# DLRM tower on one core: four late tables, uneven product sets, and a new order of the engines' work

## The chip, the cores and the metric

The kernel runs on one core of one Trainium2 chip. The metric is the device time of one execution in microseconds.

## The reference

For 512 samples, 26 embedding tables give one row of 128 words each, picked by an id per sample and table. Together with a dense row they are 27 fields. The 351 products of two different fields go, with the dense row before and behind them, through three layers:

```python
e = jnp.stack([tbl_0[ids[:, 0]], ..., tbl_25[ids[:, 25]]], axis=1)
combined = jnp.concatenate([dense[:, None, :], e], axis=1)          # 512 x 27 x 128
inter = jnp.einsum('bfd,bgd->bfg', combined, combined)
z = jnp.concatenate([dense, inter[:, iu, ju]], axis=1)              # iu, ju: triu_indices(27, k=1)
h = jnp.concatenate([z, dense], axis=1)                             # 512 x 607
h = jnp.maximum(h @ W_top1 + b_top1, 0.0)                           # 512 wide
h = jnp.maximum(h @ W_top2 + b_top2, 0.0)                           # 256 wide
y = h @ W_top3                                                      # 1 wide
```

## The kernel before, in words

The batch is cut into four tiles (t = 0 to 3) of 128 samples. CT holds all fields of all samples with the 128 words on the partitions. A field gets there in one of two ways.

**Gathered.** GpSimd issues an indirect DMA per table and tile (L309) that puts 128 rows into `rows`, TensorE transposes them in six groups per tile (`transposes`, L364) into the two pT banks, and VectorE or ScalarE copies a group to CT (groups 0, 2, 4 by VectorE, 1, 3, 5 by ScalarE). A group waits until the group two before it has been copied. The tables are in the list GROUPS.

**Looked up.** The seven small tables of ONEHOT are loaded whole (`load_table`, L250, 125 partitions, four slots) and never gathered. TensorE spreads the ids over 125 partitions (L373, L376); VectorE compares them with the row numbers (L822, two comparisons per table), ScalarE does the last two blocks (L600, L605); ScalarE casts the table to its high part (`high_part`, L582) and VectorE subtracts that to get the low part (`low_part`, L805, in four pieces); TensorE multiplies both parts by the one-hot matrix (`look_up`, L386, 8 high and 8 low matmuls), and ScalarE copies the result to CT. Tables are numbered here by the order of their loads, 0 to 6. The tables of LATE (fields 12, 21, 22; loads 7 to 9) are gathered for tiles 0 and 1 and looked up for tiles 2 and 3 (`spread_late_ids` L407, `late_one_hot` L837, `look_up_late` L417 with 10 + 10 matmuls, `late_rows_found`).

**Per tile**, `products(t)` (L437, 128 matmuls in four sets, one PSUM bank each) computes the pair products of four samples at a time. For each set ScalarE copies the base columns to MG (`base_columns`, L582), and VectorE merges the others in (`merge`, L753). When all four sets are merged, 16 pieces are moved from MG to Z (`move`): by VectorE (L744, L740) and ScalarE (L582). Then `layer1` (two dense matmuls, L443, and eight with Z, L450, for each of four blocks), `hidden1` (L783, L643), `layer2` (L469), `hidden2` (L789, L648), `layer3` (L477) and `result` (L794). In the last tile a part of the pieces is moved after half of the sets. `fill` (L459) issues matmuls whose result nobody uses.

Every engine runs a fixed list written out by hand, and semaphores order them. SP issues the loads: ids, tables 0 to 3, then a table 4, 5, 6 each followed by a third of the 60 copies that bring the pair weights into w1z (L259, L261), then table 7, the two loads of w1x, tables 8 and 9, w2, b1, b2, w3. A load into a reused slot waits for the low part of the table that was there. VectorE adds the two halves of w1x (L858) ahead of layer 1.

## Time and profile before

| | us |
|---|---|
| median of 3 executions | 115.28 (115.11 to 115.86) |
| the profiled execution | 114.2 |
| its span, first to last instruction | 112.4 |
| TensorE busy in it | 101.3 |
| VectorE, ScalarE, GpSimd busy | 78.7, 69.0, 71.0 |

The span begins with the first instruction; all times of rows are counted from there. The busy time of TensorE is modelled from the ends of pipelined matmuls, so a busy TensorE is not one at its peak. A bracket behind a row gives the idle time of the engine in front of it and what ended it.

### The profile page before, as it was taken

How to read it: one execution, taken by the hardware profiler on the slowest of the kernel's cores; microseconds unless marked ns; L12 is line 12 of the kernel's file. 1: busy time of each engine (PE TensorE's matmuls, PEld its weight loads, DVE VectorE, ACT ScalarE, POOL GpSimd, SP SyncE). 2: the span in 40 equal slices, each digit the busy share in tenths (PEclk: the TensorE clock that was granted, in tenths of full speed). 3: DMA queues.
4: the chain of work that ended last, by engine and by line, in shares of the span. 5: the costliest groups of instructions: out<-in, count | busy, mean ns of one | idle time of the engine just before them, and what ended most of it. 6: DMA issues, size and time to landing. Idle time of an engine off the chain costs nothing.

```text
span 112.4 us, 2688 instructions
## 1 busy us (share of the span) xinstructions
PE 101.3 (90%) x1045; PEld 86.4 (77%) x1045; DVE 78.7 (70%) x149; ACT 69.0 (61%) x126; POOL 71.0 (63%) x82
## 2 busy tenths in 40 slices
PE   3968999999999999974998998999699898899993
PEld 3726866868677887954998987999699796798991
DVE  4798999899999975559778489985348524079211
ACT  7498988969998953079994372066338605257021
POOL 4577677777777787777777677767776774000000
DMA  3999999987648999994221212121221221000000
GB/s 48 228 242 232 214 198 188 183 194 181 171 71 220 227 195 227 201 253 91 80 63 47 51 48 70 47 53 47 69 54 47 47 69 48 6 0 6 0 0 1
DMA packets 7275, 12.40 MB, mean 110 GB/s; under 512 B 3292, under 2 KB 4316, under 8 KB 7251
## 3 DMA queue, kind: packets, MB, share of 16 engines
q1 hardware_dynamic: 5023, 7.65, 31.3%
q0 software_dynamic: 2240, 4.59, 17.3%
q8 instruction: 8, 0.13, 0.5%
q14 instruction: 4, 0.03, 0.1%
HBM read 12.23 MB, written 0.00 MB: 109 GB/s over the span
## 4 chain that ended last, share of the span: by engine, by line
PE 40%; SPq 17%; DMA 16%; DVE 11%; ACT 8%; issue 6%; POOL 1%; POOLq 0%; DVEq 0%; ACTq 0%
DMA tab<-in_tbl_dram 13%; PE pS L450 12%; PE pS L437 9%; SPq L259 8%; SPq L261 7%; PE pS L417 5%; DVE Z L744 4%; PE pT L364 3%; PE pS L443 3%; DVE MG L753 3%; DVE low L805 3%; DMA rows<-in_tbl_dram,ids_sb 2%; PE pT L482 2%; SPq L250 2%; ACT high L582 2%
## 5 line engine op out<-in xcount | busy, mean ns | idle before, releaser
L309 POOL DMA_INDIRECT rows<-in_tbl_dram,ids_sb x70 | 69.6, 994 | 22.3 <-issue 19.8
L822 DVE TENSOR_TENSOR onehot<-row_f,pS 125x1536 fp32r<-125x1536 f32 x14 | 23.8, 1741 | 0.6 <-PE pS L373 0.6
L437 PE MATMUL pS<-CT 128*64 128x54 f32 x512 | 15.8, 222 | 1.6 <-ACT CT L582 1.6
L437 PEld LDWEIGHTS pS<-CT 128*64 128x64 f32 x512 | 15.3, 138 | 2.3 <-ACT CT L582 1.5
L386 PE MATMUL pS<-onehot,high 125*128 125x512 f32 x56 | 16.4, 439 | 0.6 <-ACT high L582 0.6
L582 ACT COPY CT<-pT 128x512 f32<-128x512 f32 (+2 forms) x12 | 10.9, 906 | 8.6 <-PE pT L364 8.6
L805 DVE TENSOR_TENSOR low<-tab,high 125x256 fp32r<-125x256 f32 (+1 forms) x40 | 15.0, 433 | 0.4 <-ACT high L582 0.4
L450 PE MATMUL pS<-Z,w1z 128*128 128x128 f32 x112 | 15.0, 277 | 0.2 <-ACT Z L582 0.2
L386 PE MATMUL pS<-onehot,low 125*128 125x512 f32 x56 | 14.2, 395 | 0.0
L753 DVE COPY_PREDICATED MG<-mask,pS 128x208 f32<-128x208 int32 x16 | 5.9, 390 | 11.6 <-ACT MG L582 11.6
L450 PEld LDWEIGHTS pS<-Z,w1z 128*128 128x128 f32 x112 | 13.6, 192 | 0.5 <-DVE Z L740 0.3
L386 PEld LDWEIGHTS pS<-onehot,high 125*128 125x128 f32 x56 | 11.0, 208 | 3.6 <-ACT high L582 1.0
L582 ACT CAST high<-tab 125x1024 fp32r<-125x1024 f32 (+1 forms) x10 | 11.2, 1119 | 4.0 <-DMA tab<-in_tbl_dram 4.0
L740 DVE COPY CT<-pT 128x384 f32<-128x384 f32 (+3 forms) x12 | 9.3, 772 | 6.1 <-PE pT L364 6.1
L582 ACT COPY CT<-pS 128x512 f32<-128x512 f32 (+3 forms) x11 | 9.4, 876 | 5.9 <-PE pS L386 4.1
L386 PEld LDWEIGHTS pS<-onehot,low 125*128 125x128 f32 x56 | 10.7, 190 | 2.6
L364 PE MATMUL pT<-ident,rows 128*128 128x128 f32 x70 | 11.1, 279 | 0.8 <-DMA rows<-in_tbl_dram,ids_sb 0.8
L582 ACT COPY Z<-MG 27x128 f32<-27x128 f32 (+1 forms) x37 | 10.2, 276 | 2.6 <-DVE MG L753 2.1
L582 ACT COPY MG<-pS 128x224 f32<-128x224 f32 x16 | 5.2, 349 | 8.7 <-PE pS L437 8.0
L364 PEld LDWEIGHTS pT<-ident,rows 128*128 128x128 f32 x70 | 7.9, 141 | 3.2 <-issue 1.7
L837 DVE TENSOR_TENSOR onehot<-row_f,pS 125x1280 fp32r<-125x1280 f32 x6 | 8.6, 1481 | 2.2 <-PE pS L407 2.2
L600 ACT ACTIVATE away<-pS,row_f 125x512 f32<-125x512 f32 x14 | 8.8, 683 | 1.4 <-PE pS L376 1.4
(57 smaller groups left out, 110.5 us busy)
## 6 DMA issues: line engine op xcount, KB each, us to landing
tab<-in_tbl_dram SPq DMA_DIRECT2D x7, 480.0 KB
tab<-in_tbl_dram SPq DMA_DIRECT2D x3, 600.0 KB
rows<-in_tbl_dram,ids_sb POOLq DMA_INDIRECT x70, 3.7
w1x<-in_W_top_dram SPq DMA_DIRECT2D x2, 256.0 KB, 11.4
w_sb<-in_W_top_dram SPq DMA_DIRECT2D x1, 512.0 KB, 19.6
w1z<-in_W_top_dram SPq DMA_DIRECT2D x14, 26.0 KB
dense_sb<-in_r_dense_output_dram SPq DMA_DIRECT2D x1, 256.0 KB, 4.6
w1z<-in_W_top_dram SPq DMA_DIRECT2D x16, 4.0 KB
```

Of the source, the lines that this page charges most:

```text
L259: sp.dma_start(w1z[p0:p0 + parts, k, :], src).then_inc(wz_in, 16)
L309: pool.indirect_dma_start(out=rows[t % 2][:, PLACE[f], :], out_offset=None, in_=tables[f - 1][:, :], in_offset=bass.IndirectOffsetOnAxis(a ...
L364: last = nc.tensor.transpose(pT[i % 2][:, n, :], rows[t % 2][:, PLACE[f], :], ident[:, :])
L386: last = nc.tensor.matmul(pF[i % 2], part[:, i % 2, k * DIM:(k + 1) * DIM], onehot[:, i % 2, k, :], start=(part is high and k == 0), stop= ...
L437: last = nc.tensor.matmul(gram_bank(t, r)[HALF * h:HALF * (h + 1), :, :, q], both.rearrange("p c f -> p (c f)"), both[:, :, 0:FIELDS], sta ...
L450: last = nc.tensor.matmul(layer1_block(t, m), w1z[:, k, m * P:(m + 1) * P], Z[t % 2][:, :, k, :], start=False, stop=(k == KZ - 1))
L582: return nc.scalar.copy(dst, src)
L600: last = nc.scalar.activation(away[:, a, :], pJ[i % 2][0:PT, :], ACT.Abs, bias=rows_of(i)[:, k:k + 1], scale=-1.0)
L740: return nc.vector.tensor_copy(dst, src)
L753: nc.vector.copy_predicated(merged_columns(t, r, SHIFT), keep, gram_bank(t, r)[:, :, 0:SHIFT, :]).then_inc(merged, 1)
L805: last = nc.vector.tensor_tensor(low[:, i % 2, cols], tab[:, i % TABS, cols], high[:, i % 2, cols].bitcast(fp32), ALU.subtract)
L822: nc.vector.tensor_tensor(onehot[:, i % 2, ks, :], rows_of(i)[:, ks, None].to_broadcast(shape), pI[i % 2][0:PT, None, :].to_broadcast(shap ...
```

## The change

Field 17 becomes the fourth late table (gathered in tiles 0 and 1 only; 1250 rows), and the late tables' places in PSUM change. Table 7 is loaded in front of the last third of the pair weights and is cast and subtracted ahead of the first products; table 9 and the new table 10 are loaded behind the small weights. The four product sets have 9, 9, 9 and 5 quads of samples in place of 8 each. Layers 2 and 3 of tiles 0 and 1 write into banks of the products, and the wait of layer 1 for the result row goes. In the seven first look-ups, half of the subtractions stand between the two comparisons. The second look-up moves ahead of products 1, the orders of the three engines change as shown, one fill goes and half of layer 2 takes the place of another. The diff, in places cut to its core:

```diff
@@ -20,11 +20,11 @@
-LATE = [12, 21, 22]
+LATE = [12, 21, 22, 17]
-ROWS = {1: 1000, 12: 1250, 13: 1000, 18: 1000, 20: 1000, 21: 1250, 22: 1250, 23: 1000, 24: 1000, 26: 1000}
+ROWS = {1: 1000, 12: 1250, 13: 1000, 17: 1250, 18: 1000, 20: 1000, 21: 1250, 22: 1250, 23: 1000, 24: 1000, 26: 1000}
@@ -36,8 +36,8 @@
-LATE_IDS = ((4, 0), (0, 0), (0, 1))
-LATE_FOUND = ((5, 0), (1, 0), (2, 0))
+LATE_IDS = ((4, 0), (1, 0), (0, 0), (0, 1))
+LATE_FOUND = ((5, 0), (0, 0), (1, 0), (0, 0))
@@ -56,17 +56,19 @@
-SETS = 4
-PER_SET = PQ // SETS
+SET_BOUNDS = (0, 9, 18, 27, PQ)
+SETS = len(SET_BOUNDS) - 1
+PER_SET = max(b - a for a, b in zip(SET_BOUNDS, SET_BOUNDS[1:]))
-ACT_MOVES = (12, 8, 8)
+ACT_MOVES = (10, 8, 8)
-EARLY_MOVES = (6, 2)
+EARLY_MOVES = (3, 1)
@@ -170,11 +172,16 @@
             return pS[:, bank, half * LATE_BATCH:(half + 1) * LATE_BATCH]
         def layer2_block(t, m):
-            return pS[:, (3, 0)[m], 0:P] if t == TILES - 1 else pH[m][:, 2, :]
+            if t == TILES - 2:
+                return pH[m][:, 2, :]
+            return pS[:, (3, 0)[m] if t == TILES - 1 else 1 + m, 0:P]
         def layer3_row(t):
-            return pS[0:1, 3, P:2 * P] if t == TILES - 1 else pY
+            if t == TILES - 2:
+                return pY
+            return pS[0:1, 3, P:2 * P] if t == TILES - 1 else pS[0:1, 3, 0:P]
         def layer1_block(t, m):
             if t == TILES - 1:
@@ -270,17 +277,19 @@
             each = -(-len(pieces) // (NOH - TABS))
             for i in range(TABS, NOH):
                 load_table(i)
+                if i == NOH - 1:
+                    load_table(NOH)
                 load_pairs(pieces[(i - TABS) * each:(i - TABS + 1) * each])
-            load_table(NOH)
             sp.dma_start(w1x[:, 0, :], w1[0:DIM, :]).then_inc(wx_in, 16)
             sp.dma_start(w1x[:, 1, :], w1[DIM + PAIRS:2 * DIM + PAIRS, :]).then_inc(wx_in, 16)
             load_table(NOH + 1)
-            load_table(NOH + 2)
             sp.dma_start(w2_sb[:, :, :], w2.rearrange("(m p) n -> p m n", p=P)).then_inc(w2_in, 16)
             with nc.allow_non_contiguous_dma(reason="a few hundred bias and weight words"):
                 sp.dma_start(b1_sb[:, :], b1.rearrange("(m p) -> p m", p=P)).then_inc(small_in, 16)
                 sp.dma_start(b2_sb[:, :], b2.rearrange("(m p) -> p m", p=P)).then_inc(small_in, 16)
                 sp.dma_start(w3_sb[:, :], w3.rearrange("(m p) o -> p (m o)", p=P)).then_inc(small_in, 16)
+            load_table(NOH + 2)
+            load_table(NOH + 3)
             sp.wait_ge(y_ready, TILES)
             sp.dma_start(out.rearrange("b o -> o b"), y[:, :]).then_inc(out_done, 16)
             sp.wait_ge(out_done, 16)
@@ -316,13 +325,13 @@
         def gram_bank(t, r):
-            return pG[(SETS * t + r + 1) % GRAM_BANKS]
+            return pG[(SETS * t + r + 1) % GRAM_BANKS][:, :, :, 0:SET_BOUNDS[r + 1] - SET_BOUNDS[r]]
         def merged_columns(t, r, n):
-            return MG[t % 2][:, :, 0:n, r * PER_SET:(r + 1) * PER_SET]
+            return MG[t % 2][:, :, 0:n, of_sets(r, r)]
         def of_sets(first, last):
-            return slice(first * PER_SET, (last + 1) * PER_SET)
+            return slice(SET_BOUNDS[first], SET_BOUNDS[last + 1])
         def move_merged(copy, moves, t, samples):
@@ -400,6 +409,9 @@
+                elif j == 1:
+                    pe.wait_ge(merged, 1)
@@ -407,9 +419,15 @@
-            def look_up_late(j):
+            def look_up_late(j, between=()):
+                if j == 1:
+                    pe.wait_ge(merged, SETS)
+                elif j == 2:
+                    pe.wait_ge(h2_dve, 1)
                 def found_by(part, ks):
@@ -420,6 +438,8 @@
+                for t, g in between:
+                    transposes(t, g)
@@ -427,12 +447,21 @@
+                if t >= 2 and r == 2:
+                    pe.wait_ge(y_ready, t - 1)
-                for q in range(PER_SET):
+                if n == 2 * GRAM_BANKS - 1:
+                    pe.wait_ge(late_ready, 2)
+                if n == 3 * GRAM_BANKS - 1:
+                    pe.wait_ge(late_ready, NL + 1)
+                for q in range(SET_BOUNDS[r + 1] - SET_BOUNDS[r]):
-                        first = t * P + QUADS * (r * PER_SET + q) + PAIR * h
+                        first = t * P + QUADS * (SET_BOUNDS[r] + q) + PAIR * h
@@ -458,12 +487,15 @@
-            def layer2(t):
-                if t < TILES - 1:
+            def layer2(t, parts=(0, 2)):
+                if t < TILES - 2:
+                    pe.wait_ge(merged, SETS * (t + 1) + 2)
+                elif t == TILES - 2:
-                for k0, ready in ((0, h1_dve), (2, h1_act)):
-                    pe.wait_ge(ready, t + 1)
+                for k0 in parts:
+                    pe.wait_ge(h1_act if k0 else h1_dve, t + 1)
@@ -472,6 +504,9 @@
             def layer3(t):
+                if t < TILES - 2:
+                    pe.wait_ge(merged, SETS * (t + 1) + 3)
@@ -508,8 +543,6 @@
             def layer1(t, ms=range(M1)):
-                if t:
-                    pe.wait_ge(y_ready, t)
@@ -520,52 +553,53 @@
             products(0)
             transposes(1, 0)
             transposes(1, 1)
+            spread_late_ids(1)
             look_up_late(0)
             transposes(1, 2)
             pe.wait_ge(wz_in, 16 * len(pieces))
             pe.wait_ge(w1s_ready, 1)
             layer1(0, (0, 1))
-            transposes(1, 3)
             pe.wait_ge(late_ready, 1)
             layer1(0, (2, 3))
+            transposes(1, 3)
             transposes(1, 4)
             transposes(1, 5)
-            fill(3, SETS)
+            look_up_late(1)
             products(1)
             pe.wait_ge(w2_in, 16)
             pe.wait_ge(small_in, 16 * SMALL)
             layer2(0)
             transposes(2, 0)
-            layer3(0)
-            spread_late_ids(1)
             spread_late_ids(2)
+            spread_late_ids(3)
             layer1(1)
             transposes(2, 1)
-            look_up_late(1)
+            look_up_late(2)
             transposes(2, 2)
             transposes(2, 3)
-            look_up_late(2)
             transposes(2, 4)
-            transposes(2, 5)
+            look_up_late(3, [(2, 5)])
+            layer3(0)
             pe.wait_ge(late_ready, NL)
             products(2)
             layer2(1)
             transposes(3, 0)
             transposes(3, 1)
+            layer1(2)
             layer3(1)
-            layer1(2)
             transposes(3, 2)
             transposes(3, 3)
             fill(3, 3 * SETS)
             transposes(3, 4)
-            fill(2, 3 * SETS)
+            layer2(2, (0,))
             transposes(3, 5)
             fill(2, 3 * SETS)
             t = TILES - 1
             products(t)
-            layer2(t - 1)
+            layer2(t - 1, (2,))
             pe.wait_ge(merged, SETS * t + 2)
             for m in range(M1):
@@ -665,7 +699,13 @@
             def late_rows_found(j):
                 act.wait_ge(found_ps, NOH + j + 1)
-                copy(all_columns(LATE[j], EARLY), by_quadrant(late_found(j))).then_inc(late_ready, 1)
+                if j < NL - 1:
+                    copy(all_columns(LATE[j], EARLY), by_quadrant(late_found(j))).then_inc(late_ready, 1)
+                else:
+                    for t in range(TILES - EARLY):
+                        copy(all_columns(LATE[j], EARLY)[:, t:t + 1, :, :], by_quadrant(late_found(j))[:, t:t + 1, :, :]
+                             ).then_inc(late_ready, 1)
             for i in range(NOH):
                 if i == 0:
@@ -684,11 +724,11 @@
                 for g in FIRST_GROUPS.get(i, ()):
                     if BY_ACT[g]:
                         group(0, g)
+            high_part(NOH)
             act.wait_ge(found_ps, NOH)
             f, row = ONEHOT[NOH - 1], pF[(NOH - 1) % 2]
             copy(all_columns(f)[:, 0:1, :, :], by_quadrant(row)[:, 0:1, :, :]).then_inc(found_ready, 1)
             copy(all_columns(f)[:, 1:TILES, :, :], by_quadrant(row)[:, 1:TILES, :, :]).then_inc(found_ready, 1)
-            high_part(NOH)
             def groups(t, gs):
                 for g in gs:
@@ -699,36 +739,37 @@
                 base_columns(0, r)
             act.wait_ge(z_zero, 2)
             move(0)
+            late_rows_found(0)
             groups(1, (0, 1))
-            late_rows_found(0)
             high_part(NOH + 1)
             groups(1, (2, 3))
             high_part(NOH + 2)
+            hidden1(0)
             groups(1, (4, 5))
-            hidden1(0)
+            late_rows_found(1)
             for r in range(SETS):
                 base_columns(1, r)
-            move(1, 0, 2)
+            move(1)
             hidden2(0)
-            move(1, 1, 2)
+            high_part(NOH + 3)
             groups(2, (0, 1))
             hidden1(1)
-            late_rows_found(1)
+            late_rows_found(2)
             groups(2, (2, 3))
-            late_rows_found(2)
             groups(2, (4, 5))
+            late_rows_found(3)
             for r in range(SETS):
                 base_columns(2, r)
-            move(2, 0, 2)
+            move(2)
             hidden2(1)
-            move(2, 1, 2)
             groups(3, (0, 1))
             hidden1(2)
             groups(3, (2, 3, 4, 5))
-            for r in range(SETS - 1):
+            for r in range(SETS - 2):
                 base_columns(3, r)
             move_last_early(LAST_MOVES[1][:EARLY_MOVES[1]])
-            base_columns(3, SETS - 1)
+            for r in range(SETS - 2, SETS):
+                base_columns(3, r)
             move_last()
             hidden2(2)
             hidden1(3)
@@ -749,7 +790,7 @@
             def merge(t, r):
-                keep = mask[:, None, :, None].to_broadcast([P, PAIR, SHIFT, PER_SET])
+                keep = mask[:, None, :, None].to_broadcast([P, PAIR, SHIFT, SET_BOUNDS[r + 1] - SET_BOUNDS[r]])
             def move(t, part=0, parts=1):
@@ -796,15 +837,16 @@
             def pad(t):
-            def low_part(i):
+            def low_part(i, parts=range(LOW_PARTS)):
-                for part in range(LOW_PARTS):
+                for part in parts:
-                last.then_inc(low_ready, 1)
+                if parts[-1] == LOW_PARTS - 1:
+                    last.then_inc(low_ready, 1)
@@ -817,19 +859,20 @@
-                for ks in (slice(0, FIRST_PART), slice(FIRST_PART, KT[i] - KA)):
+                for half, ks in enumerate((slice(0, FIRST_PART), slice(FIRST_PART, KT[i] - KA))):
-                low_part(i)
+                    low_part(i, range(half * LOW_PARTS // 2, (half + 1) * LOW_PARTS // 2))
             def late_one_hot(j):
-                dve.wait_ge(spread_late, NL if j else 1)
+                dve.wait_ge(spread_late, NL if j >= 2 else j + 1)
@@ -850,47 +893,46 @@
                     if not BY_ACT[g]:
                         group(t, g)
+            low_part(NOH)
             late_one_hot(0)
             for r in range(SETS):
                 merge(0, r)
-            low_part(NOH)
             dve.wait_ge(wx_in, 32)
             nc.vector.tensor_tensor(w1s[:, :], w1x[:, 0, :], w1x[:, 1, :], ALU.add).then_inc(w1s_ready, 1)
+            move(0)
             groups(1, (0, 1))
-            move(0)
+            late_one_hot(1)
             groups(1, (2, 3))
+            low_part(NOH + 1)
             hidden1(0)
-            low_part(NOH + 1)
             groups(1, (4, 5))
             low_part(NOH + 2)
             for r in range(SETS):
                 merge(1, r)
-            move(1, 0, 2)
+            move(1)
             hidden2(0)
-            move(1, 1, 2)
-            result(0)
             groups(2, (0,))
-            late_one_hot(1)
             late_one_hot(2)
+            late_one_hot(3)
             hidden1(1)
+            low_part(NOH + 3)
             groups(2, (2, 3))
             pad(2)
             groups(2, (4, 5))
+            result(0)
             pad(3)
             for r in range(SETS):
                 merge(2, r)
-            move(2, 0, 2)
+            move(2)
             hidden2(1)
-            move(2, 1, 2)
-            result(1)
             groups(3, (0, 1))
             hidden1(2)
+            result(1)
             groups(3, (2, 3, 4, 5))
             merge(3, 0)
             merge(3, 1)
-            move_last_early(LAST_MOVES[0][:4])
+            move_last_early(LAST_MOVES[0][:EARLY_MOVES[0]])
             merge(3, 2)
-            move_last_early(LAST_MOVES[0][4:EARLY_MOVES[0]])
             merge(3, 3)
             move_last()
             hidden2(2)
```

## Rows read from the trace of the kernel before

**Rows 1.** The page: the span, and its group of GpSimd's gathers (columns as its part 5).
```profile
span 112.4 us, 2688 instructions
...
L309 POOL DMA_INDIRECT rows<-in_tbl_dram,ids_sb x70 | 69.6, 994 | 22.3 <-issue 19.8
```

**Rows 2.** GpSimd in order of time: start, duration, line, operation, idle before and releaser.
```profile
54.39 0.94 POOL L309 DMA_INDIRECT rows<-in_tbl_dram,ids_sb  x1 [0.30 <-PE pT L364]
...
93.30 0.94 POOL L309 DMA_INDIRECT rows<-in_tbl_dram,ids_sb  x1 [0.30 <-PE pT L364]
```

**Rows 3.** TensorE in order of time, the last tile.
```profile
95.86 0.33 PE L364 MATMUL pT<-ident,rows 128*128 128x128 f32 x1 [0.47 <-DMA rows<-in_tbl_dram,ids_sb]
...
96.86 3.94 PE L437 MATMUL pS<-CT 128*64 128x54 f32 x128 [0.22 <-ACT CT L582]
...
103.86 1.13 PE L450 MATMUL pS<-Z,w1z 128*128 128x128 f32 x8 [0.18 <-ACT Z L582]
```

**Rows 4.** VectorE in order of time, tables 0 and 6.
```profile
5.18 3.42 DVE L822 TENSOR_TENSOR onehot<-row_f,pS 125x1536 fp32r<-125x1536 f32 x2 [0.63 <-PE pS L373]
8.99 1.43 DVE L805 TENSOR_TENSOR low<-tab,high 125x256 fp32r<-125x256 f32 x4 [0.39 <-ACT high L582]
...
35.89 3.40 DVE L822 TENSOR_TENSOR onehot<-row_f,pS 125x1536 fp32r<-125x1536 f32 x2
```

**Rows 5.** TensorE in order of time, first and last look-up.
```profile
8.94 3.70 PE L386 MATMUL pS<-onehot,high 125*128 125x512 f32 x8 [0.64 <-ACT high L582]
...
39.06 2.11 PE L386 MATMUL pS<-onehot,high 125*128 125x512 f32 x8
...
42.96 0.38 PE L407 MATMUL pS<-idr,pick 26*125 26x256 f32 x1
```

**Rows 6.** SP's queue in order of time: two tables and the last small load.
```profile
25.33 0.67 SPq L250 DMA_DIRECT2D tab<-in_tbl_dram  x2
...
32.28 0.67 SPq L250 DMA_DIRECT2D tab<-in_tbl_dram  x2
...
50.12 0.96 SPq L283 DMA_DIRECT2D w_sb<-in_W_top_dram  x1
```

**Rows 7.** ScalarE in order of time: casts of tables 6 and 7, a group's copy.
```profile
36.05 1.06 ACT L582 CAST high<-tab 125x1024 fp32r<-125x1024 f32 x1
...
47.61 1.26 ACT L582 CAST high<-tab 125x1280 fp32r<-125x1280 f32 x1 [3.47 <-DMA tab<-in_tbl_dram]
...
57.10 1.07 ACT L582 COPY CT<-pT 128x512 f32<-128x512 f32 x1 [0.19 <-PE pT L364]
```

**Rows 8.** The tile w1x: from issue to landing, over its two loads.
```profile
DMA to landing us min/median/max: 6.4/11.4/16.4
```

**Rows 9.** VectorE in order of time: moves, subtractions, late comparisons.
```profile
53.21 1.09 DVE L744 TENSOR_TENSOR Z<-MG 27x128 f32<-27x128 f32 x4
...
60.02 1.71 DVE L805 TENSOR_TENSOR low<-tab,high 125x320 fp32r<-125x320 f32 x4
...
69.26 5.68 DVE L837 TENSOR_TENSOR onehot<-row_f,pS 125x1280 fp32r<-125x1280 f32 x4
```

**Rows 10.** The chain that ended last, in order of time (start, us, what).
```profile
76.80 2.37 PE pS L417 x20
...
90.73 0.89 PE pS L450 x8
```

**Rows 11.** TensorE in order of time: products of tiles 1 and 2.
```profile
60.70 3.94 PE L437 MATMUL pS<-CT 128*64 128x54 f32 x128 [0.29 <-ACT CT L582]
...
80.27 3.94 PE L437 MATMUL pS<-CT 128*64 128x54 f32 x128 [0.89 <-ACT CT L582]
```

**Rows 12.** VectorE's groups by shape: group copies, merges, one block of hidden1.
```profile
L753 DVE COPY_PREDICATED MG<-mask,pS 128x208 f32<-128x208 int32 x16 | 5.9, 390 | 11.6 <-ACT MG L582 11.6
...
L740 DVE COPY CT<-pT 128x384 f32<-128x384 f32 x6 | 5.0, 831 | 3.4 <-PE pT L364 3.4
...
L783 DVE TENSOR_SCALAR h<-pS,b_sb 128x128 f32<-128x128 f32 x7 | 2.2, 344 | 5.3 <-PE pT L450 1.9 <-PE pS L450 1.8 <-DMA w_sb<-in_W_top_dram 1.5
```

## The prediction, made before the changed kernel ran

> **What bounds the kernel now.** I read the page's head and groups first, then GpSimd, and last TensorE, VectorE and ScalarE in order of time. The execution has a span of 112.4 us, and GpSimd issues 70 gathers, each about 0.95 us with 0.30 us of idle in front of it [rows 1]: one per 1.25 us. The first gather of tile 2 starts at 54.39, the last of tile 3 at 93.30 [rows 2], 31 steps in 38.91 us, so GpSimd never waits. TensorE idles 0.47 us in front of the transpose of that last gather, after fills that it runs only to pass the time; the transpose starts at 95.86, the last tile's products at 96.86, the pairs of its layer 1 at 103.86, and the span ends 8.54 us after that [rows 3]. So the gathers set the end in the last tile. But the idle time is short, and once the gathers come sooner TensorE's own chain sets the end. What decides is how much the new late table puts on that chain, so the rest of this is one walk through the engines in the new order.
>
> **The gathers.** Table 17 leaves the gathers of tiles 2 and 3: two fewer, 2 x 1.2525 = 2.5 us. The last starts at 90.80, its rows are there at 93.35. That is the most that this edit can take from the start of the last transpose.
>
> **Half subtractions between comparisons.** For table 0 the first comparison runs from 5.18; both take 3.42 us, so it ends at 6.9. The subtraction needs the high part of ScalarE, which ends at 8.9: today VectorE waits 0.39 us for it after both comparisons [rows 4]. Now it waits 2.0 us, with the second comparison behind it. VectorE is 2.05 - 0.39 = 1.65 us late from there, and each second comparison another 0.7 us (two subtractions of 0.35, a quarter of 1.43 each). It has hardly a gap to make that good until 41 us. TensorE needs that comparison after three of the eight high matmuls. Its first look-up is one whose 8 high matmuls took 3.70 us, against 2.11 later [rows 5]. The second comparison of table 0 now ends at 11.4; ten or so matmuls are left, at 0.24 us if the pace has picked up by then as before, or with some at 0.44 us: 0.45 to 1.55 us late. In the last look-up the comparison started at 35.89 before; with 1.25 us of delay (my estimate: 0.4 is regained in an idle stretch in front of a copy) and the subtractions it ends at 41.15, TensorE wants it at 39.06 + 0.73 + its own delay. Either way the look-ups end about 1.4 us late, at 44.4 instead of 42.96 [rows 5]. I see nothing that it saves: TensorE had no idle time in front of a low matmul there. Bounds: 0 to 2.
>
> **The first late table's load.** Table 7 (in load order) is issued at 32.28 today, behind all pair weights, and ScalarE waits 3.47 us for it, until 47.6; table 6 is issued at 25.33 and its cast at 36.05 does not wait [rows 6, 7]. In front of the last third of the pairs it goes out at about 27.7. If it takes no longer than table 6 (under 10.7 us), it is there by 38.4. ScalarE casts it at 42.0 to 43.2, in idle time; VectorE subtracts at 43.2 to 44.85 (1.7 us for 4 [rows 9]) and compares the late ids until 47.7 (two of 1.42, a quarter of 5.68 [rows 9]). [...]
> The queue's sum of bytes ahead of w1x is the same, so I keep its landing: its second load is issued about 0.5 us after table 7's [rows 6] and lands up to 16.4 us later, at 49.9 [rows 8].
>
> **From there to products of tile 1.** Products 0 start at 44.9 and end at 48.85 (3.94 us [rows 11], the same 128 matmuls). VectorE merges until 49.5 and waits for w1x at 49.9: here 1.4 us of lateness are just covered, only 0.4 us less of it would be wasted. Sum of weights 0.7, six moves of 0.28 [rows 9] to 52.35, copy of group 0 to 53.15. The transposes (1,2) that wait for it start at 53.2, although TensorE is through the first late look-up at 52.3. Layer 1 is four times 8 matmuls in 0.89 us [rows 10] with two dense ones ahead of each at the same pace, 4.45, and 0.3 of latency: 58.4. Transposes (1,3) 0.45, then ScalarE's copy of 1.07 us [rows 7], which (1,5) waits for, 60.0; (1,5) 0.25; the new look-up, 20 matmuls in 2.37 to 2.45 us [rows 10]: 62.7. ScalarE has cast table 9 (1.26), done two hidden rows and copied the last group by 62.2. VectorE's new comparison (2.9 us from 53.15) and the two subtractions fit in front. Products 1 start at 62.75, today 60.70 [rows 11]: +2.05 us. The look-up is 2.45 of it; the removed fill (six matmuls at 0.89/8, 0.67 us) covered a wait that stays.
>
> **From products 1 to products 2.** Merged at 67.4, moved at 69.75 (eight of 0.28; hidden2 now after them). Layer 1 no longer waits for the result row (0.5 us), and the layers in product banks cost TensorE nothing: their banks are merged long before. Then VectorE is the bound: hidden2 0.34 (as hidden1's 344 ns), a copy of 0.83 less 0.1 of overlap [rows 12], four comparisons 5.68 us [rows 9] to 76.4, two of hidden1 0.6, the added subtraction 1.6 to 78.6, and the copy of group 2 to 79.3. TensorE finishes (2,3) at 77.65 and idles 1.65 us for it. Then (2,4), the last look-up with (2,5) in it, 82.15, and the copy of one tile's quarter of the columns, 0.4: products 2 start at 82.7, today 80.27 [rows 11], +2.4 us.
>
> **From products 2 to products 3.** Products 3.95, merge 0.65, moves 2.35: pairs of layer 1 at 89.75, end 94.0 (32 matmuls at 0.89/8 and four dense blocks). Layer 3 0.25, (3,2) and (3,3) 0.7, fill, (3,4) after VectorE's copy, at 95.5, half of layer 2 0.95: the last transpose starts at 96.5, 3 us after its rows are there. Against 95.86 that is +0.65. GpSimd is then no longer in the chain, and the 2.5 us are spent.
>
> **The last tile.** The last set is 5 of 32 quads instead of 8. Its merge (0.390 us [rows 12]) and its copy by ScalarE, about as long, shrink to some 0.28, and each has slightly less in front; the moves are nine and seven pieces as before, a few longer. The half of layer 2 that was taken out shortens only TensorE's work inside a wait. Products to pairs was 7.0 us, I take 6.75 (bounds 6.4 to 7.2).
> Sum: 0.65 - 0.25 = +0.4 us.
>
> **The time.** The profiled execution took 114.2 us, 1.8 more than its span; the median shown, 115.28, is 1.1 above it. 112.8 + 1.8 + 1.1 = 115.7 us. About 1% is what a measurement of this kernel can tell from no change.
>
> **Rivals.**
> A, the forecast: TensorE's and VectorE's chain takes up the gather's gain. 115.7, own range 114.6 to 116.5. Chance 0.47.
> B, gather-bound to the end: TensorE keeps up. For it: 1.65 us of idle at 77.6, 0.9 at 52.3 and 1.1 at 58.9 are waits for copies that I have added from sequential rows, and half of them falling away would be enough to win 1.5 us. Against: the waits are for VectorE and ScalarE, which get more to do in the same place, and TensorE gets 2.45 us more. In full: last transpose 93.4, products 94.4, end 109.7, so 2.7 us less: 112.6; half way 114.0. Chance 0.26.
> C, slower: table 9 comes late. Its load now stands behind the small weights, whose last issue ends at 51.1 today [rows 6], since SP is held up in those issues. It must be there when ScalarE is free at 60.0. With the 6.4 to 11.4 us that w1x's faster half needed [rows 8] it lands at 57.5 to 62.5. From 60.5 on, every microsecond moves the cast, hidden1, the copy of group 5 and products 1: up to 2 us, 117.6. For: it is ScalarE's third wait for a table. Against: the queue is nearly empty then. Chance 0.18.
> D, slower: table 7 takes its old time. ScalarE's cast now stands in front of the copy of the last looked-up rows, for which products 0 wait, so they start at 49.2 instead of 44.9: over 42.0 each microsecond counts, less 0.4; +3.9, so 119.6. Against: table 6's 10.7 us. Chance 0.05. The rest, 0.04, is a size wrong by more than I allow.
>
> **How the numbers follow.** Faster by over 1% is most of B and a little of A: 0.29. Within 1%: most of A, B's weak end and C's: 0.46. Slower: the most of C, D and a little of A: 0.25. The range takes in B half and a little more and C whole: 113.3 to 117.5.
>
> **What the profile after would show.** GpSimd's last gather at 90.8 (if not, the rival that the change doesn't do what it says). VectorE idle 2 us in front of the first subtraction, look-ups ending at 44.4, table 7 without a wait at 42. VectorE waiting for w1x near 49.9. Products 1, 2, 3 starting at 62.7, 82.7, 97.5. TensorE idle in front of transposes (2,4). The last transpose released by an engine, not by a gather. A wait for a DMA in front of ScalarE's cast near 60 speaks for C. I would be wrong if products 3 start before 95 or after 99.

## The result, and the profile after

The changed kernel takes 116.58 us (median of 12 runs, 115.69 to 117.41) and the kernel before 114.60 (12 runs in the same rounds): slower, ratio 1.017 with an interval of 1.013 to 1.021. The forecast was +0.4 us, with "within 1%" as the likeliest case; it came out at +2.0. The 116.58 lies in the stated range (113.3 to 117.5) and just above the forecast's own one (114.6 to 116.5), but that is helped by luck: the kernel before, which the sum took at 115.28, came out at 114.60 in these rounds. In the later rounds the changed kernel was measured again: 116.18 against 114.07, ratio 1.024 (1.019 to 1.029). Ratios leave disturbed runs of either kernel out, so they need not equal the ratio of two medians.

The page of the changed kernel: its span, the busy times, GpSimd's group, and the merges, which now come in two shapes.

```profile
span 115.3 us, 2726 instructions
...
PE 103.8 (90%) x1054; PEld 88.1 (76%) x1054; DVE 84.2 (73%) x154; ACT 69.7 (60%) x126; POOL 68.0 (59%) x80
...
L318 POOL DMA_INDIRECT rows<-in_tbl_dram,ids_sb x68 | 66.6, 979 | 21.9 <-issue 20.1
...
L794 DVE COPY_PREDICATED MG<-mask,pS 128x234 f32<-128x234 int32 (+1 forms) x16 | 7.4, 479 | 8.3 <-ACT MG L616 7.7
```

Two gathers are gone [rows 1], TensorE has 2.5 us more work and VectorE 5.5. This execution began its id comparisons 0.95 us late, because the ids came at 4.5 us. A second profile of the same kernel (span 114.0) has no such delay, so it is the one to hold against the rows of before. VectorE in order of time, table 0:

```profile
5.19 1.75 DVE L864 TENSOR_TENSOR onehot<-row_f,pS 125x1536 fp32r<-125x1536 f32 x1 [0.63 <-PE pS L382]
9.00 0.76 DVE L846 TENSOR_TENSOR low<-tab,high 125x256 fp32r<-125x256 f32 x2 [2.05 <-ACT high L616]
9.68 1.75 DVE L864 TENSOR_TENSOR onehot<-row_f,pS 125x1536 fp32r<-125x1536 f32 x1
```

Where VectorE waited 0.39 us [rows 4] it waits 2.05, with the second comparison behind it. TensorE in order of time in the same execution, the first and the last look-up:

```profile
8.95 1.65 PE L395 MATMUL pS<-onehot,high 125*128 125x512 f32 x3 [0.31 <-ACT high L616]
11.48 2.50 PE L395 MATMUL pS<-onehot,high 125*128 125x512 f32 x5 [0.88 <-DVE onehot L864]
13.78 2.73 PE L395 MATMUL pS<-onehot,low 125*128 125x512 f32 x8
16.43 0.49 PE L382 MATMUL pS<-idr,pick 26*125 26x512 f32 x1
...
41.05 2.41 PE L395 MATMUL pS<-onehot,high 125*128 125x512 f32 x8
43.30 2.03 PE L395 MATMUL pS<-onehot,low 125*128 125x512 f32 x8
45.26 0.38 PE L419 MATMUL pS<-idr,pick 26*125 26x256 f32 x1
```

The first look-up stops for 0.88 us after three matmuls, its next five take 2.50 us, and even its low ones 2.73, where eight at the usual pace take 2.03. It ends 2.00 us late; the same two rows of before, the low matmuls and what follows them:

```profile
12.48 2.02 PE L386 MATMUL pS<-onehot,low 125*128 125x512 f32 x8
14.43 0.49 PE L373 MATMUL pS<-idr,pick 26*125 26x512 f32 x1
```

The last look-up's high matmuls are stretched to 2.41 (2.11 in [rows 5]). The look-ups end at 45.26 instead of 42.96. The same execution from products 1 on:

```profile
79.59 0.30 PE L373 MATMUL pT<-ident,rows 128*128 128x128 f32 x1 [1.53 <-DVE CT L781]
...
82.86 3.94 PE L466 MATMUL pS<-CT 128*64 128x54 f32 x128
...
94.49 0.60 PE L512 MATMUL pS<-h,w_sb 128*1 128x128 f32 x4
95.02 0.87 PE L373 MATMUL pT<-ident,rows 128*128 128x128 f32 x6
95.72 0.83 PE L488 MATMUL pS<-ident 128*128 128x128 f32 x6
96.56 0.30 PE L373 MATMUL pT<-ident,rows 128*128 128x128 f32 x1
96.70 1.12 PE L501 MATMUL pS<-h,w_sb 128*128 128x128 f32 x8
97.66 0.27 PE L373 MATMUL pT<-ident,rows 128*128 128x128 f32 x1
97.77 0.61 PE L488 MATMUL pS<-ident 128*128 128x128 f32 x4
98.60 3.94 PE L466 MATMUL pS<-CT 128*64 128x54 f32 x128 [0.22 <-ACT CT L616]
...
105.45 1.13 PE L479 MATMUL pS<-Z,w1z 128*128 128x128 f32 x8 [0.93 <-ACT Z L616]
```

TensorE waits 1.53 us for VectorE's copy of group 2, as walked. The last transpose starts at 97.66 and waits for nothing. GpSimd issued the last gather at 89.86:

```profile
89.86 0.94 POOL L318 DMA_INDIRECT rows<-in_tbl_dram,ids_sb  x1 [0.30 <-PE pT L373]
```

From that issue to the last transpose it is 7.80 us, where before it was 2.56 [rows 2, 3], so the gathers are out of the chain by more than 5 us: 3.44 were won on this pair of profiles, and 1.80 is TensorE being late. (The last issue falls between 89.11 and 92.76 in the ten other profiles with four late tables, and between 92.00 and 93.30 in the three with three, so the 3.44 holds some chance; the two gathers that are gone account for 2.5.) The last products start 1.74 us later than before [rows 3]. From there to the pairs of layer 1 it is 6.85 us instead of 7.00.

### The profile page after: what moved, and what is told of

It is laid out like the page before. It is cut to its first block, busy times and chain, and to the rows that moved or that the text cites. A ratio compares the mean times of both kernels' runs of the same rounds, so it can differ in the third digit from the quotient of the medians.

```text
span 115.3 us, 2726 instructions
## 1 busy us (share of the span) xinstructions
PE 103.8 (90%) x1054; PEld 88.1 (76%) x1054; DVE 84.2 (73%) x154; ACT 69.7 (60%) x126; POOL 68.0 (59%) x80
## 4 chain that ended last, share of the span: by engine, by line
PE 50%; DVE 25%; issue 10%; ACT 10%; DMA 3%; SPq 0%; DVEq 0%; ACTq 0%
PE pS L395 11%; PE pS L466 10%; PE pS L479 8%; DVE onehot L864 8%; PE pS L435 6%; DVE low L846 6%; PE pT L373 4%; DVE onehot L880 4%; ACT Z L616 4%; DVE MG L794 3%; DMA idt<-in_ids_by_table_dram 3%; PE pS L501 2%; DVE CT L781 2%; PE pS L512 2%; DVE Z L785 2%
## 5 line engine op out<-in xcount | busy, mean ns | idle before, releaser
L318 POOL DMA_INDIRECT rows<-in_tbl_dram,ids_sb x68 | 66.6, 979 | 21.9 <-issue 20.1
L846 DVE TENSOR_TENSOR low<-tab,high 125x256 fp32r<-125x256 f32 (+1 forms) x44 | 17.3, 443 | 4.0 <-ACT high L616 4.0
L395 PE MATMUL pS<-onehot,high 125*128 125x512 f32 x56 | 17.1, 445 | 1.4 <-DVE onehot L864 0.9
L616 ACT COPY CT<-pT 128x512 f32<-128x512 f32 (+3 forms) x12 | 10.3, 857 | 11.1 <-PE pT L373 11.0
L395 PE MATMUL pS<-onehot,low 125*128 125x512 f32 x56 | 15.2, 416 | 0.0
L794 DVE COPY_PREDICATED MG<-mask,pS 128x234 f32<-128x234 int32 (+1 forms) x16 | 7.4, 479 | 8.3 <-ACT MG L616 7.7
L616 ACT CAST high<-tab 125x1024 fp32r<-125x1024 f32 (+1 forms) x11 | 12.5, 1132 | 0.0
L880 DVE TENSOR_TENSOR onehot<-row_f,pS 125x1280 fp32r<-125x1280 f32 x8 | 11.4, 1488 | 0.0
L616 ACT COPY MG<-pS 128x252 f32<-128x252 f32 (+1 forms) x16 | 5.8, 364 | 9.2 <-PE pS L466 8.6
L616 ACT COPY Z<-MG 27x128 f32<-27x128 f32 (+3 forms) x34 | 9.5, 278 | 2.8 <-DVE MG L794 2.5
```

The source lines that it names most:

```text
L318: pool.indirect_dma_start(out=rows[t % 2][:, PLACE[f], :], out_offset=None, in_=tables[f - 1][:, :], in_offset=bass.IndirectOffsetOnAxis(a ...
L395: last = nc.tensor.matmul(pF[i % 2], part[:, i % 2, k * DIM:(k + 1) * DIM], onehot[:, i % 2, k, :], start=(part is high and k == 0), stop= ...
L616: return nc.scalar.copy(dst, src)
L794: nc.vector.copy_predicated(merged_columns(t, r, SHIFT), keep, gram_bank(t, r)[:, :, 0:SHIFT, :]).then_inc(merged, 1)
L846: last = nc.vector.tensor_tensor(low[:, i % 2, cols], tab[:, i % TABS, cols], high[:, i % 2, cols].bitcast(fp32), ALU.subtract)
L880: nc.vector.tensor_tensor(late_onehot(i)[:, ks, :], rows_of(i)[:, ks, None].to_broadcast(shape), late_ids(j)[0:PT, None, :].to_broadcast(s ...
```

## The experiments

All were timed against the kernel before, in three groups of rounds (it had a median of 114.00, 114.07 and 114.00 in them). Medians of different groups are compared only by what they lie above or below it. "Start of products 0, 1, 2, 3" is read from TensorE in order of time in each one's profile; the second profile of the changed kernel has 45.80, 62.99, 82.86, 98.60.

**Whole subtractions.**

```diff
-                for half, ks in enumerate((slice(0, FIRST_PART), slice(FIRST_PART, KT[i] - KA))):
+                for ks in (slice(0, FIRST_PART), slice(FIRST_PART, KT[i] - KA)):
...
-                    low_part(i, range(half * LOW_PARTS // 2, (half + 1) * LOW_PARTS // 2))
+                low_part(i)
```

> The changed kernel with all four subtractions behind both comparisons again, as before. Theory L (the pause in the first look-up is the main miss of the forecast): the look-ups end 2.6 us earlier on their own clock (they took 3.6 us longer in the changed kernel, of which 0.9 was a later start), and w1x's landing near 50 gives back about half of it: 1.3 to 2.2 us faster than the changed kernel, so a ratio to the kernel before of 0.998 to 1.006. Rival T (the tail of tile 3 and the late table are the miss, and the front is hidden by w1x): under 0.5 us faster, ratio 1.013 or more.

Measured: 115.16 us, before 114.00, ratio 1.017 (1.010 to 1.023). By the ratio nothing was gained, as rival T has it; by the medians 0.8 us (1.16 above the kernel before, and not 1.98); by the profile 1.8 us. The profiled span is 112.2, and products 0 to 3 start at 43.66, 61.11, 80.99, 96.81: 2.14, 1.88, 1.87 and 1.79 us ahead. All of what is won at the front but 0.35 us arrives at the end, so theory L holds in the profile:

```profile
8.96 3.78 PE L395 MATMUL pS<-onehot,high 125*128 125x512 f32 x8 [0.65 <-ACT high L616]
12.54 2.11 PE L395 MATMUL pS<-onehot,low 125*128 125x512 f32 x8
14.59 0.49 PE L382 MATMUL pS<-idr,pick 26*125 26x512 f32 x1
...
39.21 2.11 PE L395 MATMUL pS<-onehot,high 125*128 125x512 f32 x8
...
43.66 3.94 PE L466 MATMUL pS<-CT 128*64 128x54 f32 x128 [0.16 <-ACT CT L616]
...
96.81 3.94 PE L466 MATMUL pS<-CT 128*64 128x54 f32 x128 [0.31 <-ACT CT L616]
```

Part of the gap between profile and time lies outside the span: an execution of the changed kernel takes 1.8 us more than its span, one of this kernel 2.1 to 2.2, in every run. A cleaner comparison follows below, with layer 2 in one piece on both sides.

**Whole subtraction for table 0 alone.**

```diff
+                    if i:
+                        low_part(i, range(half * LOW_PARTS // 2, (half + 1) * LOW_PARTS // 2))
+                if i == 0:
+                    low_part(i)
```

> Halves kept for tables 1 to 6, whole subtractions for table 0. If the loss is VectorE's wait for the first cast (2 us with the second comparison behind it) and the slow pace of the first look-up behind that pause, this is as fast as the kernel with all subtractions whole, within 0.3 us. If the loss is that every second comparison comes 0.7 us later, it stays with the changed kernel, ratio about 1.017.

Measured: 115.35 us, before 114.00, ratio 1.014 (1.007 to 1.021). In time the first expectation is met: it is within 0.3 us of the kernel with all subtractions whole (115.16). The profiles say otherwise: products 0 start at 45.11, only 0.69 earlier (45.80 - 45.11), which leaves 1.45 of the 2.14 us to the later comparisons. TensorE in order of time, the last look-up of this kernel:

```profile
39.50 0.95 PE L395 MATMUL pS<-onehot,high 125*128 125x512 f32 x3
41.34 1.44 PE L395 MATMUL pS<-onehot,high 125*128 125x512 f32 x5 [0.89 <-DVE onehot L864]
42.62 2.03 PE L395 MATMUL pS<-onehot,low 125*128 125x512 f32 x8
```

With less delay at the front, TensorE waits for the second comparison here instead. In the changed kernel itself there is no such wait: TensorE starts the last look-up 1.84 us later than with whole subtractions (41.05 against 39.21), exactly as late as it ended the first (16.43 against 14.59), and only 0.30 us more comes in the last one. So the two costs overlap, and how much is put down to each depends on which is taken away first. Nor is one profile of each enough. Less the lateness of the id comparisons in each, products 0 start at 45.8 to 46.5 in the four profiles with all halves (the next experiment's among them), at 45.1 here, and at 43.5 to 44.6 in the eight with whole subtractions in the new order. So the times put nearly all of the cost on table 0 and the profiles about half; how it divides stays open. The halves together cost some 2 us at products 0.

**The kernel before with halved subtractions.** (The same edit, made to the kernel before.)

```diff
-                for ks in (slice(0, FIRST_PART), slice(FIRST_PART, KT[i] - KA)):
+                for half, ks in enumerate((slice(0, FIRST_PART), slice(FIRST_PART, KT[i] - KA))):
...
-                low_part(i)
+                    low_part(i, range(half * LOW_PARTS // 2, (half + 1) * LOW_PARTS // 2))
```

> The kernel before with the halved subtractions alone. The first look-ups end about 2.6 us later there too. By the theory that the cost shows only where nothing covers it, table 7 (which lands at 47.6 and holds up ScalarE) and the gathers at the end (last rows at 95.8) hide most: 0 to 0.9 us slower, ratio 1.000 to 1.008. If it costs the same everywhere: 2 us, ratio 1.017, and the whole result of the change would be this one edit.

Measured: 113.70 us, before 114.00, ratio 1.005 (1.000 to 1.010). Its products 0 start at 46.27, 2.8 us later than in the profile of before (43.49), products 1 at 61.35 (60.70 [rows 11]), and the last at 96.31 (96.86 [rows 3]). In the changed kernel 1.8 of 2.1 us reach the end; here all of 2.8 us vanish, three quarters of them already before products 1. The row that takes them up is TensorE's wait in front of the low matmuls of table 7's look-up, first in the kernel before, then here:

```profile
52.02 1.42 PE L417 MATMUL pS<-onehot,low 125*128 125x256 f32 x10 [1.65 <-DVE low L805]
```
```profile
52.71 1.41 PE L417 MATMUL pS<-onehot,low 125*128 125x256 f32 x10 [0.44 <-DVE low L805]
```

The low part is made from ScalarE's cast, which waits 3.47 us for the table's load in the kernel before [rows 7] and not at all here. The remaining 0.6 us go at the end, where the kernel before waits 0.28 and 0.47 us for gathered rows and this one does not; its last gather happened to be issued 0.96 us earlier (92.34).

**Layer 2 of tile 2 in one piece.**

```diff
-            layer2(2, (0,))
+            fill(2, 3 * SETS)
...
-            layer2(t - 1, (2,))
+            layer2(t - 1)
```

> The changed kernel with layer 2 of tile 2 whole behind the last products and the fill of two back in its place. In the changed kernel that half takes 0.95 us ahead of the last transposes (97.99 to 98.95), and TensorE idles 0.93 us later for the moves. Theory: the last transpose starts about 0.7 us earlier and the idle time takes the half back: 0.5 to 0.8 us faster than the changed kernel, ratio 1.010 to 1.013. Rival: ScalarE's copy of group 3 sets the last transpose (97.22 + 0.82) and nothing is gained, ratio 1.017.

Measured: 115.54 us, before 114.00, ratio 1.019 (1.013 to 1.025). By the medians it is 1.5 us above the kernel before instead of 2.0, by the ratios nothing is gained, so the time does not resolve it. In the profile products 2 to 3 take 15.23 us instead of 15.74, so 0.5 us, and the piece costs nothing behind the last products: 6.85 us from there to the pairs, as with the half.

**The changed kernel again.** (No edit.)

> The changed kernel itself, unaltered, for a time and a profile on the chip and in the rounds of the next three. Its profile at hand started its id comparisons 0.95 us late (the ids came at 4.5 instead of 3.6 us). Theory: that start is chance; with the ids at 3.6 the products of tiles 0 to 3 start near 46.1, 63.3, 83.2 and 98.9. Ratio 1.017 as before, median 1.5 to 2.2 us above the kernel before.

Measured: 116.18 us, before 114.07, ratio 1.024 (1.019 to 1.029). The ids came 0.95 us earlier in its profile, and the products start within 0.4 us of what was written.

**Whole subtractions and layer 2 in one piece.**

```diff
-                    low_part(i, range(half * LOW_PARTS // 2, (half + 1) * LOW_PARTS // 2))
+                low_part(i)
...
-            layer2(2, (0,))
+            fill(2, 3 * SETS)
...
-            layer2(t - 1, (2,))
+            layer2(t - 1)
```

> Whole subtractions and layer 2 of tile 2 in one piece. The two edits gave 2.2 us and 0.5 us in the profiles by themselves. If they sit in a row on one chain: last products at about 96.3, 2.7 us faster than the changed kernel in the same rounds, 0 to 0.8 us slower than the kernel before. If one hides the other: no faster than with whole subtractions alone (0.8 to 2.2 us faster than the changed kernel).

Measured: 114.67 us, before 114.07, ratio 1.008 (1.004 to 1.012). 1.5 us faster than the changed kernel in the same rounds, 2.1 us of loss down to 0.6. Beside the kernel with layer 2 in one piece (1.019, 1.013 to 1.025), from which it differs in the subtractions alone, the intervals do not overlap: the halves cost 1.2% by the ratios, 0.9 us by the medians (1.54 and 0.60 above the kernel before), and 1.76 us at the start of the last products (98.79 against 97.03). It is less than the sum that I expected; products 3 start at 97.03, not 96.3. The profile shows one reason, TensorE in order of time, the first look-up:

```profile
9.05 3.78 PE L395 MATMUL pS<-onehot,high 125*128 125x512 f32 x8 [0.69 <-ACT high L616]
12.62 3.09 PE L395 MATMUL pS<-onehot,low 125*128 125x512 f32 x8
```

There is no pause, and yet the low matmuls took 3.09 us, a microsecond more than in the kernel with whole subtractions alone (2.11). So when the slow pace of the start ends differs between executions with the same edits at this place, and it moves everything behind it by up to a microsecond.

**The fourth table's subtraction split around the copy of group 2** (on the kernel before this one).

```diff
-            low_part(NOH + 3)
+            low_part(NOH + 3, range(LOW_PARTS // 2))
             groups(2, (2, 3))
+            low_part(NOH + 3, range(LOW_PARTS // 2, LOW_PARTS))
```

> As the one before, and the subtraction for the fourth late table is split in two around VectorE's copy of group 2 of tile 2, which transposes (2,4) wait for (1.5 us of idle TensorE). Theory: VectorE sets products 2 by this row of work, TensorE can do the high matmuls beside the second half, and products 2 start 0.7 to 1.0 us earlier, of which all reaches the end since the gathers are 3 us ahead. Rival: the look-up's low matmuls wait as long as before, under 0.3 us.

Measured: 114.00 us, before 114.07, ratio 1.001 (0.997 to 1.005), another 0.67 us. Products 1 to 2 take 19.07 us instead of 19.86 in the one before. TensorE's wait in front of (2,4) shrinks from 1.53 us:

```profile
78.04 0.30 PE L373 MATMUL pT<-ident,rows 128*128 128x128 f32 x1 [0.68 <-DVE CT L781]
```

**Transposes (1,3) back between the halves of layer 1** (on the kernel with the split subtraction).

```diff
             layer1(0, (0, 1))
+            transposes(1, 3)
...
             layer1(0, (2, 3))
-            transposes(1, 3)
```

> As the one before, and transposes (1,3) go back between the two halves of layer 1 of tile 0. In the changed kernel ScalarE idles 2.85 us in front of its copy of that group, and TensorE 0.98 us behind it. Theory: products 1 start 0.9 to 1.2 us earlier and all of it reaches the end; with the other edits the kernel is then 0.5 to 1.5 us faster than the kernel before (products 3 near 94.4, a wait for the gathers that end at 93.3 comes near). Rival: products 1 then wait for ScalarE's copy of group 5 instead, behind its cast, under 0.4 us.

Measured: 113.71 us, before 114.07, ratio 0.997 (0.994 to 1.000): 0.3 us less than without the edit, not the 0.9 to 1.2 of the theory; it is the rival's size. The profiled execution (116.29 us, 2.6 above the median) shows a cost that neither reading had. TensorE in order of time, then its windows (length, busy time of PE, PEld, DVE, ACT, POOL, granted clock, DMA share, GB/s):

```profile
57.22 0.66 PE L373 MATMUL pT<-ident,rows 128*128 128x128 f32 x4 [1.92 <-DMA rows<-in_tbl_dram,ids_sb]
...
57.94 1.36 PE L479 MATMUL pS<-Z,w1z 128*128 128x128 f32 x8
...
59.52 1.91 PE L479 MATMUL pS<-Z,w1z 128*128 128x128 f32 x8
```
```profile
53.00:57.20 4.20, 2.31 (x21) 2.12 (x19) 4.20 (x6) 2.09 (x2) 3.03 (x4) 1.00 0.66 157
57.20:61.30 4.10, 4.08 (x25) 4.08 (x26) 1.09 (x4) 2.10 (x2) 3.14 (x4) 0.66 0.21 62
```

The rows of the group weren't there, and behind the wait the clock was granted at 0.66 for 4 us, so eight matmuls took up to 1.91 us in place of 1.06. That the edit causes it isn't shown: the mean granted clock of this execution, 0.985, is also on record for two of the twelve without the edit (115.66 and 115.93 us).

**Three late tables** (against the kernel with the split subtraction, which this one's other edits match). Field 17 is gathered again; its load, spread, comparisons, cast, subtraction, look-up and copy are left out.

```diff
-LATE = [12, 21, 22, 17]
+LATE = [12, 21, 22]
...
-            look_up_late(3, [(2, 5)])
+            transposes(2, 5)
```

> The kernel with whole subtractions, layer 2 in one piece and the subtraction split around the copy, without the fourth late table: field 17 is gathered again (70 gathers), and its load, spread, comparisons, cast, subtraction, look-up and copy are left out. Theory (the fourth table trades one bound for another of the same size): the gathers set the end again, the last transpose near 95.9 and the last products near 96.8, so no faster than with the table, within 0.4 us, ratio 0.998 to 1.005. Rival (the fourth table is a pure loss, TensorE's chain sets the end in both): 1.5 to 2.5 us faster.

Measured: 114.19 us, before 114.00, ratio 1.004 (0.998 to 1.010). With the table (the kernel with the split subtraction, in other rounds) it was 1.001. From products 1 to 2 it takes 17.35 us and not 19.07, so 1.72 less; from products 2 to 3 it takes 16.69 and not 15.23, so 1.46 more, as TensorE waits for gathered rows again:

```profile
92.02 0.66 PE L372 MATMUL pT<-ident,rows 128*128 128x128 f32 x4 [0.48 <-DMA rows<-in_tbl_dram,ids_sb]
...
94.53 0.33 PE L372 MATMUL pT<-ident,rows 128*128 128x128 f32 x1 [0.48 <-DMA rows<-in_tbl_dram,ids_sb]
```

Within what these times can tell, the fourth table is a trade of equal sizes.

**Layer 3 of tile 1 later** (on the kernel with the split subtraction).

```diff
             layer1(2)
-            layer3(1)
...
             transposes(3, 4)
-            fill(2, 3 * SETS)
+            layer3(1)
```

> Whole subtractions, layer 2 in one piece, split subtraction, and layer 3 of tile 1 moved from ahead of transposes (3,2) to between (3,4) and (3,5), in place of a fill, with VectorE's copy of its row behind its last group. I took 0.25 us for that layer, TensorE spent 0.53. Theory: it sits on the chain to the last products, which start 0.4 to 0.5 us earlier than the 96.5 without the move (on the same start), 0.5 us ahead of the kernel before; ratio 0.993 to 0.999. Rival: ScalarE's copy of group 3 sets the last transpose and only 0 to 0.2 us come.

Measured: 113.80 us, before 114.00, ratio 1.000 (0.994 to 1.006). Products 2 to 3 take 14.79 us instead of 15.23, as expected; but in this execution TensorE waited twice for gathered rows ahead of products 1, which started at 62.54, so the last products start at 96.37. In the time the gain is not resolved.

**The same with transposes (1,3) back.**

```diff
+            transposes(1, 3)
...
             layer1(0, (2, 3))
-            transposes(1, 3)
```

> As the one before, with transposes (1,3) back between the halves of layer 1 of tile 0. In its one profile so far that place made TensorE wait 1.92 us for the gathered rows, and the granted clock fell to 0.66 of full for the next 4 us. Theory: in most executions the rows are there and it gains 0.3 to 0.9 us over the one before (ratio 0.990 to 0.996), in some it loses 2. Rival: the wait is the rule and it is slower than the one before.

Measured: 113.24 us, before 114.00, ratio 0.994 (0.989 to 0.999), the fastest of all: products 3 at 95.73, span 111.1. It still lost time to loads in its profile: TensorE waited 0.58 us for gathered rows ahead of the second look-up, and ScalarE 1.00 us for table 9:

```profile
58.36 1.26 ACT L615 CAST high<-tab 125x1280 fp32r<-125x1280 f32 x1 [1.00 <-DMA tab<-in_tbl_dram]
```

**The same as the last but one with even sets.**

```diff
-SET_BOUNDS = (0, 9, 18, 27, PQ)
+SET_BOUNDS = (0, 8, 16, 24, PQ)
```

> As the kernel with layer 3 later, with even sets of 8, 8, 8, 8 quads. By the forecast the uneven sets are worth 0.25 us in the last tile (the profile gave 6.85 us from products to pairs, against 7.00): 0.1 to 0.3 us slower than with 9, 9, 9, 5. Rival: the merges of 9 quads take 0.51 us against 0.39 for 8, more than their share, so even sets are as fast or up to 0.3 us faster.

Measured: 113.85 us, before 114.00, ratio 1.008 (1.004 to 1.012), beside 113.80 and 1.000 with uneven sets. The medians say equal, the ratios 0.8% slower, so the time doesn't settle it. Products to pairs takes 6.89 us (103.71 - 96.82): within 0.3 us either way. VectorE's merges of 8 quads take 390 ns, those of 9 take 510:

```profile
L793 DVE COPY_PREDICATED MG<-mask,pS 128x208 f32<-128x208 int32 x16 | 6.0, 390 | 8.9 <-ACT MG L615 8.4 <-issue 0.5
```

## Why the prediction was right and where it was wrong

The side and the main mechanism were right: the gathers come earlier by more than the 2.5 us forecast, the chain of TensorE and VectorE takes all of it, and the kernel doesn't get faster. The size was not: +0.4 forecast, +2.0 measured. Step by step, with the profile that has the ids on time:

- **Gathers**: last one predicted at 90.80, seen at 89.86. GpSimd left the chain.
- **Half subtractions**: this is the term that was mis-sized most. VectorE is idle 2.05 us against 2.0, but the look-ups end 2.3 us late and not 1.4. The first look-up alone ended 2.00 us late, outside the 0.45 to 1.55 that I had allowed: a pause of 0.88, then high and low matmuls that went on at the slow pace (2.50 for five, 2.73 for eight). The last look-up added 0.30. I had let the later comparisons set the end ("either way", 1.4), and TensorE's own lateness set it. Of the 2.00 us, 0.71 is that the low matmuls took 2.73 and not 2.02, which may be chance. The halves as a whole cost 1.8 us at the last products in two pairs of profiles and about 0.8 to 0.9 by the medians; only 0.3 of that gap is the time outside the span.
- **Table 7** was there, cast at 42.6 without a wait: rival D is out. Rival C did not happen here: table 9's cast at 60.02 waited for no load. It was near: in the fastest variant the cast waited for the load until 58.36.
- **The load of w1x**: forecast at 49.9, so that lateness up to 0.4 us would be covered. With whole subtractions VectorE adds its halves at 48.21 without a wait, so it had landed by then, and the wait that I built in at 49.9 wasn't there. The Trainium skill ("DMA: Bandwidth & Descriptors", "Queues, rings and completion order") says that each DMA engine takes the descriptors of a ring in their order. The traces agree with it as far as table 7 goes, which is now issued ahead of the last third of the pair weights and was there at 42.59, where before ScalarE waited for it until 47.61 [rows 7]. That w1x would stay where it was came from my own sum of bytes, which the traces refute: it lands 12.0 to 14.3 us after its issue at most in the profiles of the new order that show it, instead of 16.4 [rows 8].
- **Products 1 and 2**: forecast 62.75 and 82.7, seen 62.99 and 82.86. The look-ups were 0.9 us later than forecast, and the way from products 0 to 1 took 17.19 us and not 17.85, 0.4 of which is the wait that wasn't there. Good agreement at two marks was chance in part.
- **Products 2 to 3**: 14.8 us forecast, 15.74 seen. Layer 3 takes 0.53 and not 0.25, the fill takes 0.84 (95.72 to 96.56) where the sum leaves 0.55 for it, the pairs of layer 1 start 0.2 later and take 0.2 longer. I saw half of layer 2 in front of the last transpose (0.95 us) and counted it; that it could stand behind the products for nothing only the run with it whole showed.
- **Last tile**: 6.75 forecast, 6.85 seen.

The sum of the misses at the last products is 1.1 us in this profile; the time shows 1.6. Of the remaining 0.5 us, 0.4 may be that the profiled execution, 115.79 us, is the fastest of its six, 0.4 below their median; the rest I can't place. The start alone (ids, slow pace) moves an execution by up to a microsecond.

What the whole comes to: the kernel before had its cover at the end (a wait for gathers) and in front of products 1 (a wait for table 7). Halved subtractions in it change nothing that can be measured. The change removed both covers in order to win time, and with them gone nearly all the lateness of the first look-ups went through to the end. The halves are 0.8 to 1.8 us of the 2.0, by the measure one takes; layer 2 in two pieces is 0.5 and the order around the copy of group 2 another 0.7. With these mended the kernel is level with the one before, and the fourth table neither wins nor loses.

## What to carry to other kernels

When a change takes away a wait that covered others, price each of its other edits without cover, and test each alone on the new kernel and on the old one: one that is free there can cost 1 to 2 us here. An edit that puts a wait on a second engine between two steps of the first delays everything behind it, so look at the first pass of the loop by itself, where the other engine isn't ahead yet. Two delays on one path are neither a sum nor a maximum: run each alone, and take more than one profile of each before splitting a cost between them.

## What the runs showed of the hardware that I had not expected

- The slow pace of the first look-up ends at different times in executions of nearly the same program. Its eight low matmuls took 2.02, 2.03, 2.11, 2.29, 2.37, 2.57, 2.57, 2.91, 3.07 and 3.09 us in ten profiles without the pause, and 2.73, 3.02, 3.21 and 3.44 in four with it. The pause may prolong it; the ranges overlap, so that isn't shown. The granted clock reads 1.00 in a window over that stretch (12 to 17 us), so only the durations show it.
- Behind 1.92 us of waiting, after a stretch in which TensorE was busy 2.31 of 4.20 us, the granted clock was 0.66 as a mean over 4.1 us, so a part of them at 1.2 GHz, and 0.88 over the next 2.7. In other profiles waits of 1.5 us went by at 1.00.
- A merge of 234 elements per partition takes 510 ns, one of 208 390, one of 130 380. The time is not in proportion.
- With tables 9 and 10 (in one profile 9 alone) loaded after the small weights, gathered rows of tile 1 came late in five of twelve profiles (waits of 0.38 to 1.92 us between 55 and 60 us), and in neither of the two with the old order of loads. That the loads are the cause is argued from their place, and not shown.
- The time outside the span is 1.8 us in every run of the kernel before, of the changed kernel and of three variants, and 2.1 to 2.2 in every run of the eight with four late tables and table 0's subtraction whole. It hides 0.3 to 0.4 us of what whole subtractions win in the span. No run shows where it comes from.
